# Projection weights of a gated linear attention layer: loads released per slot, and outputs spread over PSUM banks

## The diff under test

Each projection gets its own place in PSUM (q banks 0-1, k banks 2-3, v banks 4-7, g banks 0-3). The wait for everything and the empty instruction that released the loads are gone. `c.wsl` remembers, for each 512-column piece of `WSLAB`, the count of TensorE's semaphore at which its last reader is done, and a load waits for that alone (and for the load before it on the same semaphore). The first matmul of q, k and v waits for the vector and scalar work ahead of the half; that of g waits for the copies of q and k out of PSUM. The low-rank product (L825) waits for the copy of v, and no longer for the Silu and the product with `GNWT`. The loads of Wo wait for the readers of their slots, not for the transposes.

```diff
--- before.py
+++ after.py
@@ -77,6 +77,8 @@
         self.lw2 = {i: 0 for i in range(16)}
         self.lyb = 0
         self.xnt_ts = [0, 0]
+        self.last_silu = 0
+        self.wsl = [0] * 8
 
 
 def build_program(upto="full", dbg=()):
@@ -734,41 +736,51 @@
     X, XNF, ps = B["X"], B["XNF"], B["ps"]
     base_ch = hf * 2
     gch0 = tt * 4 + base_ch
-
-    def proj2(wt, wcols, evac):
+    half_v0 = c.vs
+
+    def proj2(wt, wcols, evac, bank0, extra_v, extra_s):
         nslab = wcols // 512
         nslots = min(4, 4096 // wcols)
-
-        @blk.tensor
-        def _pre(t):
-            t.wait_ge(vsem, c.vs)
-            t.wait_ge(ssem, c.ss)
-            t.nop().then_inc(tsem, 1)
-            c.ts += 1
-        base_ts = c.ts
-
         dma_waits = []
+        mm_ts0 = c.ts
+        mm_ts = [mm_ts0 + dc + 1 for dc in range(8)]
+        wsl0 = list(c.wsl)
 
         @blk.sync
         def _(e):
             for dc in range(8):
                 slot = dc % nslots
-                e.wait_ge(tsem, base_ts if dc < nslots else base_ts + dc - nslots + 1)
+                if dc >= nslots:
+                    e.wait_ge(tsem, mm_ts[dc - nslots])
+                else:
+                    prev = max(wsl0[i] for i in range(slot * nslab, (slot + 1) * nslab))
+                    if prev:
+                        e.wait_ge(tsem, prev)
                 sem = sq4[dc % 4]
+                if c.sq4[dc % 4]:
+                    e.wait_ge(sem, c.sq4[dc % 4])
                 e.dma_start(out=B["WSLAB"][:, slot * wcols: slot * wcols + wcols],
                             in_=bass.AP(wt.tensor, dc * 128 * wcols,
                                         [[wcols, 128], [1, wcols]])).then_inc(sem, 16)
                 c.sq4[dc % 4] += 16
                 dma_waits.append((sem, c.sq4[dc % 4]))
+        for i in range(nslots * nslab):
+            c.wsl[i] = mm_ts[i // nslab + 4]
 
         @blk.tensor
         def _(t):
             for dc in range(8):
                 slot = dc % nslots
                 t.wait_ge(*dma_waits[dc])
+                if dc == 0:
+                    for w in extra_v:
+                        t.wait_ge(vsem, w)
+                    for w in extra_s:
+                        t.wait_ge(ssem, w)
                 for ch in range(2):
                     for dh in range(nslab):
-                        ii = t.matmul(ps[:, (ch * nslab + dh) * 512: (ch * nslab + dh) * 512 + 512],
+                        ii = t.matmul(ps[:, (bank0 + ch * nslab + dh) * 512:
+                                          (bank0 + ch * nslab + dh) * 512 + 512],
                                  XNF[:, dc * 512 + (base_ch + ch) * 128:
                                      dc * 512 + (base_ch + ch) * 128 + 128],
                                  B["WSLAB"][:, slot * wcols + dh * 512:
@@ -776,33 +788,41 @@
                                  start=(dc == 0), stop=(dc == 7))
                 ii.then_inc(tsem, 1)
                 c.ts += 1
-
-        evac(2 * nslab)
+                assert c.ts == mm_ts[dc]
+
+        evac(2 * nslab, bank0)
+        return mm_ts
 
     def mk_evac(dst):
-        def evac(nb):
+        def evac(nb, bank0):
             @blk.vector
             def _(v):
                 v.wait_ge(tsem, c.ts)
                 for b in range(nb):
-                    ii = v.tensor_copy(dst[:, b * 512:(b + 1) * 512], ps[:, b * 512:(b + 1) * 512])
+                    ii = v.tensor_copy(dst[:, b * 512:(b + 1) * 512],
+                                       ps[:, (bank0 + b) * 512:(bank0 + b + 1) * 512])
                 ii.then_inc(vsem, 1)
             c.vs += 1
         return evac
 
-    proj2(B["wq1"], 512, mk_evac(B["QT"]))
-    proj2(B["wk1"], 512, mk_evac(B["KT"]))
-    proj2(B["wv1"], 1024, mk_evac(B["VTT"]))
-
-    def evac_g(nb):
+    half_s0 = c.ss
+    q_mm = proj2(B["wq1"], 512, mk_evac(B["QT"]), 0, [half_v0], [half_s0])
+    q_ev = c.vs
+    k_mm = proj2(B["wk1"], 512, mk_evac(B["KT"]), 2, [half_v0], [half_s0])
+    k_ev = c.vs
+    v_mm = proj2(B["wv1"], 1024, mk_evac(B["VTT"]), 4, [half_v0], [half_s0])
+    v_ev = c.vs
+
+    def evac_g(nb, bank0):
         @blk.scalar
         def _(s):
             s.wait_ge(tsem, c.ts)
             for b in range(nb):
                 ii = s.activation(B["GT"][:, b * 512:(b + 1) * 512],
-                                  ps[:, b * 512:(b + 1) * 512], AF.Silu)
+                                  ps[:, (bank0 + b) * 512:(bank0 + b + 1) * 512], AF.Silu)
             ii.then_inc(ssem, 1)
         c.ss += 1
+        c.last_silu = c.ss
 
         @blk.vector
         def _(v):
@@ -814,12 +834,11 @@
             ii.then_inc(vsem, 1)
         c.vs += 1
 
-    proj2(B["wg1"], 1024, evac_g)
+    g_mm = proj2(B["wg1"], 1024, evac_g, 0, [q_ev, k_ev], [c.last_silu])
 
     @blk.tensor
     def _(t):
-        t.wait_ge(vsem, c.vs)
-        t.wait_ge(ssem, c.ss)
+        t.wait_ge(vsem, v_ev)
         for ch in range(2):
             for dc in range(8):
                 ii = t.matmul(ps[:, 2048 + ch * 16: 2048 + ch * 16 + 16],
@@ -1056,21 +1075,28 @@
             v.tensor_copy(B["OGF"][:, rnd * 1024:(rnd + 1) * 1024], ps[:, 3072:4096]).then_inc(vsem, 1)
             c.vs += 1
 
-    wo_ts = c.ts
-
     wo_waits = []
+    wo_ts0 = c.ts
+    wo_mm = [wo_ts0 + vb + 1 for vb in range(8)]
+
+    wsl0 = list(c.wsl)
 
     @blk.sync
     def _(e):
         for vb in range(8):
             slot = vb % 4
-            e.wait_ge(tsem, wo_ts if vb < 4 else wo_ts + vb - 3)
+            e.wait_ge(tsem, max(wsl0[2 * slot], wsl0[2 * slot + 1]) if vb < 4
+                      else wo_mm[vb - 4])
             sem = sq4[vb % 4]
+            if c.sq4[vb % 4]:
+                e.wait_ge(sem, c.sq4[vb % 4])
             e.dma_start(out=B["WSLAB"][:, slot * 1024: slot * 1024 + 1024],
                         in_=bass.AP(B["wo1"].tensor, vb * 128 * 1024,
                                     [[1024, 128], [1, 1024]])).then_inc(sem, 16)
             c.sq4[vb % 4] += 16
             wo_waits.append((sem, c.sq4[vb % 4]))
+    for i in range(8):
+        c.wsl[i] = wo_mm[i // 2 + 4]
 
     @blk.tensor
     def _(t):
@@ -1086,6 +1112,7 @@
                              start=(vb == 0), stop=(vb == 7))
             ii.then_inc(tsem, 1)
             c.ts += 1
+            assert c.ts == wo_mm[vb]
 
     @blk.vector
     def _(v):
```

## The computation

```python
q = (x @ Wq).reshape(B, T, 16, 32)
k = (x @ Wk).reshape(B, T, 16, 32)
v = (x @ Wv).reshape(B, T, 16, 64)
gk = log_sigmoid(x @ Wgk1 @ Wgk2 + bgk2) / 16.0
o = gla_scan(q, k, v, gk)            # h = h*exp(gk) + k v^T ; o = q h
g = (x @ Wg).reshape(B, T, 16, 64)
o = o * rsqrt(mean(o * o, -1) + eps) * gnw
o = o * (g * sigmoid(g))
return o.reshape(B, T, 1024) @ Wo
```

## Where the time went without the edit

| | |
|---|---|
| time, median of 2 runs | 9996.03 us (9694.5 and 10297.57) |
| time of the profiled execution | 9588.76 us |
| span of its slowest core (core 0) | 9586.7 us |
| spans of the 8 cores | 9506.1 to 9586.7 us |
| mean granted TensorE clock, core 0 | 0.850 |
| TensorE busy | 7895.3 us, 82% |
| ScalarE busy / VectorE busy | 39% / 28% |
| four projections (L771) busy on TensorE | 750.0 us, and 218.6 us idle just before them |
| median time from issue to landing, 256 KB slab of Wq / Wk | 2.7 / 2.9 us |
| the same, 512 KB slab of Wv / Wg / Wo | 3.7 / 3.6 / 3.6 us |

### One profiled run, no edit

One profiled execution on the slowest core, in us unless ns is written; L12 is line 12 of the kernel. 1 busy time (PEld: TensorE's weight loads), 2 busy tenths in 40 slices (PEclk: granted clock), 3 DMA queues, 4 the chain that ended last, 5 costly groups with the idle time before them and its releaser, 6 DMA issues. The chain is left out here.

```text
span 9586.7 us, 83540 instructions; the slowest of 8 cores (9506.1 to 9586.7 us)
## 1 busy us (share of the span) xinstructions
PE 7895.3 (82%) x30908; PEld 3802.5 (40%) x31404; DVE 2693.1 (28%) x4267; ACT 3750.4 (39%) x3568; POOL 7.5 (0%) x15
## 2 busy tenths in 40 slices
PE   4586668999997678999997677999997777999998
PEld 2354433444443434444443433444443433444443
DVE  2212112333332112333332102333333112333332
ACT  0111004565562003565562003566563003556553
POOL 0000000000000000000000000000000000000000
PEclk7656668999997678999997677999997677999997
DMA  1001112222221012222221121222321121222222
GB/s 48 0 0 35 35 53 79 95 97 93 94 97 58 35 58 71 97 95 94 95 96 52 35 70 64 99 92 93 97 93 53 44 70 57 90 97 97 93 88 95
DMA packets 207020, 696.34 MB, mean 73 GB/s; under 512 B 29088, under 2 KB 30120, under 8 KB 206624
## 3 DMA queue, kind: packets, MB, share of 16 engines
q1 hardware_dynamic: 202048, 673.27, 21.0%
q0 software_dynamic: 4576, 17.71, 0.5%
HBM read 682.51 MB, written 8.39 MB: 72 GB/s over the span
## 5 line engine op out<-in xcount | busy, mean ns | idle before, releaser
L1240 PE MATMUL ps<-XNFH,W1SH 128*128 128x512 bf16 x4012 | 1530.8, 382 | 239.8 <-DVE W1SL L1126 234.8
L1290 PE MATMUL ps<-W2SH,H1FH 128*128 128x512 bf16 x4012 | 1547.2, 386 | 77.0 <-ACT HTMP L1255 72.4
L1242 PE MATMUL ps<-XNFL,W1SH 128*128 128x512 bf16 x4012 | 1532.6, 382 | 71.1 <-DVE W1SL L1126 67.4
L1293 PE MATMUL ps<-W2SL,H1FH 128*128 128x512 bf16 x4016 | 1550.6, 386 | 5.2 <-issue 0.9
L1300 PE MATMUL ps<-W2SH,H1FL 128*128 128x512 bf16 x4012 | 1548.3, 386 | 4.4
L1244 PE MATMUL ps<-XNFH,W1SL 128*128 128x512 bf16 x4016 | 1533.2, 382 | 4.5
L1139 ACT ACT_TABLE_LOAD x512 | 656.9, 1283 | 1434.8 <-PE ps L1300 1413.9
L1147 DVE TENSOR_TENSOR W2SL<-W2SF,W2SH 128x1024 bf16<-128x1024 f32 x512 | 627.3, 1225 | 2005.5 <-ACT W2SH L1139 2005.5
L1255 ACT ACT_TABLE_LOAD x512 | 656.9, 1283 | 894.8 <-PE ps L1244 893.7
L771 PE MATMUL ps<-WSLAB,XNF 128*128 128x512 f32 x1536 | 750.0, 653 | 218.6 <-DMA WSLAB<-wq 83.1
L1126 DVE TENSOR_TENSOR W1SL<-W1SF,W1SH 128x1024 bf16<-128x1024 f32 x512 | 627.3, 1225 | 615.3 <-ACT W1SH L1118 615.3
(11 more groups left out here) (180 smaller groups left out, 4843.9 us busy)
## 6 DMA issues: line engine op xcount, KB each, us to landing
W1SF<-w SPq DMA_DIRECT2D x512, 512.0 KB, 3.6
W2SF<-w SPq DMA_DIRECT2D x512, 512.0 KB, 3.6
WSLAB<-wv SPq DMA_DIRECT2D x64, 512.0 KB, 3.7
WSLAB<-wg SPq DMA_DIRECT2D x64, 512.0 KB, 3.6
WSLAB<-wo SPq DMA_DIRECT2D x64, 512.0 KB, 3.6
WSLAB<-wq SPq DMA_DIRECT2D x64, 256.0 KB, 2.7
WSLAB<-wk SPq DMA_DIRECT2D x64, 256.0 KB, 2.9
X<-x POOLq DMA_DIRECT2D x1, 8192.0 KB, 30.1
```

What stands on the lines that cost most here:

```text
L1240: t.matmul(ps[:, ab: ab + 512], B["W1SH"][:, half + dc * 128: half + dc * 128 + 128], XH[:, dc * 512:(dc + 1) * 512], start=(dc == 0), sto ...
L1242: t.matmul(ps[:, ab: ab + 512], B["W1SH"][:, half + dc * 128: half + dc * 128 + 128], XL[:, dc * 512:(dc + 1) * 512], start=False, stop=False)
L1290: t.matmul(ps[:, yb: yb + 512], B["H1FH"][:, hsl], B["W2SH"][:, half + dh * 512: half + dh * 512 + 512], start=(hc == 0), stop=False)
L1293: t.matmul(ps[:, yb: yb + 512], B["H1FH"][:, hsl], B["W2SL"][:, half + dh * 512: half + dh * 512 + 512], start=False, stop=False)
```

## On the chip

Run time went down by 3.3%.

The changed kernel takes 0.9665 of the time of the kernel before (95% interval 0.9644 to 0.9686), so its time is 3.35% shorter. The profiled execution took 9264.26 us, against 9588.76 us before; the slowest core's span fell from 9586.7 to 9262.2 us.

What follows compares the result with a forecast made beforehand. TensorE was taken to set the pace in the projections, idle between them. Gaps of 29.6 us and clock gain of 9.2, less a 0.5 stall, gave 38 us a half, some 305 off 9588.8; a little kept back: 9320 us, range 9230 to 9450.

Steps and rivals of the forecast that it cites:

- The sum: Over the whole kernel, gaps and clock gain less the new v stall: 38 us a half, some 305 us off 9588.8.
- wait before k: Before the k projection, TensorE's idle 4.86 us a half goes nearly whole, as copies and first slabs run beside matmuls.
- wait before v, with the new stall: Before v, 5.40 us idle goes nearly whole; later slabs waiting for k's end add a stall of about 0.5 us.
- wait before g: Before the g projection, TensorE's idle 6.51 us a half goes nearly whole, as copies and first slabs run beside matmuls.
- wait before q: Before q, of 6.22 us idle, only a slab's landing, 2.7 us, goes; the wait for the residual add stays.
- wait before Wo: Before Wo, TensorE's idle 3.83 us a half goes nearly whole, as copies and first slabs run beside matmuls.
- low-rank product: The low-rank product fits under Silu and its multiply, so about 6.3 us of idle time a half goes.
- projections, from the clock: In k, v and g, records at 0.42 us instead of about 0.86 after gaps save another 9.2 us a half.
- The strongest way to no gain: Unbroken projection matmuls fall to clock 0.50, costing 84 us a half, time near 9960 us; slower was given 0.03.

## Looking back

### Why the prediction was right in its mechanism and wrong in its range

**The main cause.** First slabs are loaded while the matmuls before still run. With only the loads put back to their old, late release, and the new PSUM banks and waits kept, the four GLA stages took 2570.8 us, against 2380.0 with the whole change and 2674.4 before. With only the loads made early, and everything else as before, they took 2485.7 us: 188.7 of the 294.4 us gained. The rest is in two parts. Separate PSUM banks for q, k, v and g, with the waits that go with them, brought 50.0 us: the stages took 2435.7 us when everything of the change was there but the low-rank product still waited for Silu. Freeing that product from Silu brought the last 55.7 us. The 188.7 us of early loads and the 103.6 us of banks and waits, each made alone, add up to 292.3 of 294.4, so the parts hardly interact. On the mean of the eight cores the three parts are 192, 44 and 60 us of 296.

**The sum.** The prediction added the idle times that would go, and what k, v and g lose by starting at a granted clock of 0.50 after a gap, to 305 us off 9588.8 us. By term, over 8 halves, with the measured side from the waits and groups of both profiles:

| term | predicted, us | measured, us | from |
|---|---|---|---|
| wait before k | 38.9 | 37.6 | 37.6 before, none after |
| wait before v, with the new stall | 39.2 | 36.3 | 44.1, then 6.2 + 1.6 |
| wait before g | 52.1 | 53.9 | 53.9, then none |
| wait before q | 21.6 | 23.8 | 83.1, then 45.6 + 13.7 |
| wait before Wo | 30.6 | 17.6 | 30.3, then 12.7 |
| low-rank product | 50.3 | 58.3 | waits 50.3 + 3.6, then 22.3; records 8 x (6.98 - 3.64) |
| projections, from the clock | 73.6 | 66.3 | 750.0 - 683.7 busy |
| sum | 306 | 293.8 | 294.4 in the stages |

**Where a term was off.** Before Wo the prediction took the whole idle time of 3.83 us away and gained 2.2 of it. The load did end that gap, but the copy of the transposes out of PSUM runs in the same gap and still takes 1.58 us of it. A wait's last releaser hides the one just before it: only the difference is to be had. The low-rank product was credited with its wait alone, 6.3 us a half. It gave 7.3, because without the gap its 32 records ran at a granted clock of 1.00, in 3.64 us and not 6.98 at 0.50. For the slow starts of k, v and g the prediction divided 25.00 us by the 60 records listed in a window and got 0.42 us a record. The window cuts records at both of its ends: an unbroken row shows 55.17 us for 128, which is 0.431, and with it the slow starts in the second half of stage one come to 6.9 us and not 9.2. The 66.3 us measured are 8.3 a half, but about 12 of them are no gain of the change. In the first half of stage four of the kernel before k, v and g took 17.37, 35.51 and 35.05 us, where the other halves had 15.7 to 16.5, 29.1 to 29.5 and 29.7 to 30.3, and most of that stretch was granted 0.81. Without it some 54 us are left, 6.8 a half, for 73.6 us predicted: this is the term that was most mis-sized. The stall before v was set at 0.5 us a half and came to 1.0. The prediction saw that v's second slab can be asked for only when k ends (it held TensorE in three of eight halves), but the first slab, asked for only 3.3 us before k ends, held it in all eight. The errors partly cancel: the sum is 12 us too high, and 24 too high without the stretch at 0.81.

**The strongest way to no gain.** The prediction named a way to no gain: the gaps might be what kept the clock up, and some 94 us of unbroken float32 matmuls would run at half clock (the four rows of q, k, v and g that it rests on add up to 92.9 us). They did not: v and g ran 128 records in a row, 54 us, at a granted clock of 1.00.

**Where the forecast failed.** 9320 us was given, range 9230 to 9450. The undisturbed executions (five of the eleven timed, and the profiled one) took 9240.19 to 9264.26 us, inside the range, but the median of all eleven was 9490.25 us, above it. The step that failed is the base. The sum was taken off 9588.8 us, the profiled execution alone, though the two timed executions of the kernel before, 9694.5 and 10297.57 us, were 1.1% and 7.4% longer. That spread is in the time that was to be forecast, and neither the base nor the upper bound held any of it. In its place the runs showed that the kernel before takes 9550.8 to 10543.65 us, median 9835.74 of ten, and the changed kernel 9240.19 to 10273.2, with six of eleven above 9450. The gain itself fits both: the medians stand at 0.965 to each other, the undisturbed executions at 0.9665, and 9320 to 9588.8 is 0.972. What makes an execution long stays open. No run here changed it.

Inside the undisturbed executions the forecast was cautious. 9588.8 less the sum is 9284 us, and 36 us were kept back for gains that might differ by core. The waits did not differ: those before k, v and g fell by 127 to 131 us on each of cores 0, 2, 4 and 6. That 9264.26 us lies even below 9284 is luck. The stages gave 11 us less than the sum, and the 30 us that core 0 gained outside them come mostly from a low clock at the end of its profile before, in which the change has no part.

**Early loads and short gaps against two rules.** The Trainium skill, page "DMA: Bandwidth & Descriptors", section "Rules for kernel authors", advises to issue a DMA early and wait on its semaphore late, so that its fixed cost overlaps. The runs agree: the wait for the first k slab was 37.6 us in 8 halves before, still 26.4 with the new banks and waits but late loads, and none with the early load. The Trainium skill, page "TensorE: Matmul & The Clock Gate", section "Loop structure matters more than you think", says that a copy out of PSUM between groups of matmuls does not break the warm state, while a long wait for a DMA does. With the banks shared and the loads early, gaps of 1.65 us for copies left the granted clock at 1.00, which agrees. After the copy of four banks, with a gap of 2.84 to 3.01 us, it fell in five of eight halves, so the rule does not hold for every copy.

### What to carry to other kernels

When a streamed weight is reloaded for one product after another, release each slot by its own last reader and not by the end of everything: with four slots already there, this needs no memory, and the copies then hide only if the next product has its own PSUM banks. Price such a gap by three things: the idle time, what else waits in the same gap (it stays), and the records after it that ran at the low clock (here about 54 us in the projections and 26.7 in the low-rank product, over a quarter of the 294 us). Of the several semaphores that a matmul waits for, ask each time which of them its operands and its bank really need.

### What the runs showed of the hardware

- With the loads early and the banks shared, idle gaps of 1.65 us left TensorE's granted clock at 1.00, at each of the 16 places where they occurred. With the loads late, the gaps before k were 3.09 to 3.73 us: after the shortest the 32 records still took 13.97 us, after the seven others 15.4 to 17.0. With the loads early, 2.84 us went either way (before g, the full pace in two halves and a slower one in three), and after one gap of 3.38 us, before a q, the 32 records took 13.97 us too. So in this range the length of the gap alone does not decide. The prediction had foreseen the cost of a gap, not that a short one is free of it.
- Small matmuls gain as well from the higher clock: 32 records of 128x16 took 6.98 us at a granted clock of 0.50 and 3.64 us at 1.00.
- The v slabs took a median of 4.3 us to land, 3.7 before. Yet v stalled by only 0.4 to 0.8 us at a time, 6.2 us in all, and once by 1.64 us.
- The profile of the kernel before shows a third granted clock besides 0.50 and 1.00: over 34 us of its fourth stage it was 0.81, and the v projection there took 35.51 us for its 64 records, against 29.1 to 29.5 elsewhere. A stage total can hide such a stretch; the granted clock over its windows shows it.
- Outside the changed stages the same code took 6912.3 us in the profile before and 6882.2, 6867.8, 6867.9 and 6854.7 in the four others, a spread of 58 us, most of it in the stretch of low clock at the end of the profile before. A difference of 50 us in the total would not have been read from one profile each; the stages read it.
